# Attention probabilities turned by 32x32 blocks on VectorE and through device memory

### What does this kernel compute?

```python
scores = jnp.einsum('hnd,hmd->hnm', q2, k2) * scale + mask[None]
attn = jax.nn.softmax(scores, axis=-1)
out = jnp.einsum('hnm,hmd->hnd', attn, v2)
```

### What was edited?

TensorE's transposes go. ScalarE, in place of VectorE, normalises. VectorE turns each block of 32x32 within itself into `blocks`; one transfer writes `blocks` (128 partitions of 4,608 bytes, 576 KB) to device memory, and four transfers read it back with the blocks in their new places, over the head's own probabilities. ScalarE and VectorE then split the whole 128x1152 out of SBUF. The second head's product is run in the next pair, behind the K job. The splits of the values, of the mixed value and of the attention output move to GpSimd. Both transfers stand in SyncE's queue between the weight loads.

```diff
-            def turn_probs(j, h):
-                pe.wait_ge(prob_ready, j * 6 + (3 * h + 3))
-                for m in range(NT):
-                    for t in range(NT):
-                        last = pe.transpose(PS[:, TURN_BANKS[h][m], t * P:(t + 1) * P],
-                                            prob[:, h, t, m * P:(m + 1) * P], ident)
-                    last.then_inc(prob_turned, 1)
...
+            def blocks_out(j, h):
+                sp.wait_ge(block_ready, j * 6 + 3 * h + 3)
+                if j:
+                    sp.wait_ge(turned_in[h], 64 * j)
+                sp.dma_start(turn_dram[h], blocks).then_inc(block_out, 16)
+            def turned_back(j, h):
+                sp.wait_ge(block_out, 16 * (2 * j + h + 1))
+                for c in range(NQ):
+                    sp.dma_start(prob_flat[c * QUAD:(c + 1) * QUAD, h * NT * N:(h + 1) * NT * N].rearrange(
+                                     "j (a y) -> j a y", a=NQ),
+                                 turn_dram[h].rearrange("(a j) (c y) -> c j a y", a=NQ, c=NQ)[c]
+                                 ).then_inc(turned_in[h], 16)
...
+            for j in range(KB):
+                n = 13 + 4 * j
+                load_weights(*slot_use(n), weights[32 + n])
+                blocks_out(j, 0)
+                load_weights(*slot_use(n + 1), weights[33 + n])
+                turned_back(j, 0)
+                blocks_out(j, 1)
+                load_weights(*slot_use(n + 2), weights[34 + n])
+                turned_back(j, 1)
+                load_weights(*slot_use(n + 3), weights[35 + n])
...
+            def turned_hi(j, h):
+                act.wait_ge(turned_in[h], 64 * (j + 1))
+                act.wait_ge(pv_done, 2 * j + h)
+                act.activation(probT[0][:].rearrange("p m (a x) -> p a m x", a=NQ),
+                               prob_flat[:, h * NT * N:(h + 1) * NT * N].rearrange("p (a m x) -> p a m x", a=NQ, m=NT),
+                               ACT.Copy).then_inc(pT_hi, 1)
...
+                def normalise(h):
+                    act.wait_ge(recip_done, j * 2 + (h + 1))
+                    for t in range(NT):
+                        act.activation(prob[:, h, t, :], prob[:, h, t, :], ACT.Copy,
+                                       scale=rsum[:, h, t:t + 1]).then_inc(prob_ready, 1)
...
                 if j:
+                    turned_hi(j - 1, 1)
                 split_hi(*ahead[0])
+                split_hi(*ahead[1])
                 if j:
                     mix_hi(j - 1)
                 exps(0)
-                exps(1)
+                normalise(0)
                 if not last:
                     k2_hi(j + 1, rk)
-                split_hi(*ahead[1])
+                if j:
+                    pv_copy(j - 1, 1)
+                exps(1)
+                normalise(1)
+                split_hi(*ahead[2])
...
                 square(sq_k, 0, 7, rm)
+                turned_hi(j, 0)
+                split_hi(*ahead[3])
...
+                def turn_blocks(h):
+                    dve.wait_ge(block_out, 16 * (2 * j + h))
                     for t in range(NT):
+                        dve.wait_ge(prob_ready, j * 6 + 3 * h + t + 1)
+                        dve.transpose(blocks.rearrange("p (c m t i) -> p t m c i", c=NQ, m=NT, t=NT)[:, t],
+                                      prob[:, h, t, :].rearrange("p (m c i) -> p m c i", m=NT, c=NQ)
+                                      ).then_inc(block_ready, 1)
...
                 softmax_in(0)
+                if j:
+                    turned_lo(j - 1, 1)
                 softmax_in(1)
+                reciprocals(0)
                 split_weights(*ahead[0])
-                normalise(0)
...
+                turn_blocks(0)
                 if not last:
                     k2_lo(j + 1)
                 split_weights(*ahead[1])
+                if j:
+                    pv_sum(j - 1, 1)
+                reciprocals(1)
+                turn_blocks(1)
+                split_weights(*ahead[2])
...
                 if not last_pair:
                     column_job(*slot_use(rk), T1, 0)
+                    if j:
+                        pv(j - 1, 1)
+                pe.wait_ge(score_read, j * 6 + 7)
                 column_job(*slot_use(rq), xT, 1)
...
-                turn_probs(j, 0)
...
+                column_job(*slot_use(rv), xT, 1)
+                if not last_pair:
+                    pv(j, 0)
                 pe.wait_ge(sq_done, 2 * j + 2)
                 coefficients(j)
-                pv(j, 1)
```

More of the change, by code:

```diff
@@ L50 @@
 FIRST = 32
+QUAD = 32
+NQ = P // QUAD
 JOBS = 40
@@ L79, with score_bank @@
 BIAS_ROW = 96
[L82 to L89, removed]
+def score_bank(h, t):
+    return 1 if h and t == NT - 1 else 2 + 3 * h + t
 V2_BANKS = ((2, 3, 4), (5, 6, 7))
-C_BANKS = ((3, 4, 1), (0, 5, 2))
+C_BANKS = ((3, 4, 6), (0, 5, 2))
 E_BANKS = ((3, 2, 6), (0, 4, 5))
@@ L109, in gps_layer @@
         key_dram = nc.dram_tensor("key_dram", [CH, P], F32, kind="Internal").ap()
+        turn_dram = [nc.dram_tensor(f"turn{h}", [P, NT * N], F32, kind="Internal").ap() for h in range(2)]
         tables = [nc.dram_tensor(f"table{g}", [N * N, 1], F32, kind="Internal").ap() for g in range(STREAMS)]
@@ L137, in gps_layer @@
         attn_o = U[:, 3840:4224]
+        blocks = U[:, 4224:4224 + NT * N]
+        prob_flat = U[:, 0:2 * NT * N]
         q_part = [sb(f"q_{c}", [P, N], F32R) for c in ("hi", "lo")]
@@ L261, in gps_layer @@
         prob_ready = sem("prob_ready")
-        prob_turned = sem("prob_turned")
+        block_ready = sem("block_ready")
+        block_out = sem("block_out")
+        turned_in = [sem(f"turned_in{h}") for h in range(2)]
         pT_hi = sem("pT_hi")
@@ L354, in _ @@
                          ).then_inc(key_in[1], 16)
-            for r in range(JOBS):
-                load_weights(*slot_use(r), weights[32 + r])
-            for b in range(16):
+            def blocks_out(j, h):
[10 more added lines that the diff above has]
+                                 ).then_inc(turned_in[h], 16)
+            for r in range(13):
+                load_weights(*slot_use(r), weights[32 + r])
+            for j in range(KB):
[8 more added lines that the diff above has]
+                load_weights(*slot_use(n + 3), weights[35 + n])
+            for b in range(5, 16):
                 load_weights(*C_USES[b], weights[72 + b])
@@ L432, in _, with mix_lo, out_lo, values @@
                     mask_in if g else first_mask_in, 16)
-            pool.wait_ge(ql_ready, KB)
-            pool.dma_start(row_bo, rows[0:2, :].partition_broadcast(P)).then_inc(rows_in, 16)
-            pool.wait_ge(prob_turned, KB * 6)
+            def mix_lo(j):
+                pool.wait_ge(mh_ready, j + 1)
+                pool.tensor_tensor(T2[1][:, j, :], mix_v, T2[0][:, j, :].bitcast(F32),
+                                   ALU.subtract).then_inc(ml_ready, 1)
+            def out_lo(j):
+                pool.wait_ge(oh_ready, j + 1)
+                high, low = (T0[c][:, j, :].rearrange("p (t a i) -> p a t i", t=NT, a=NQ) for c in range(2))
+                pool.tensor_tensor(low, attn_o.rearrange("p (a t i) -> p a t i", t=NT, a=NQ), high.bitcast(F32),
+                                   ALU.subtract).then_inc(ol_ready, 1)
+            def values(j):
+                mine = v2_rows[:, :, j * P:(j + 1) * P].rearrange("p t (h d) -> p t h d", h=2)
+                pool.wait_ge(v_copied, 2 * NT)
+                if j:
+                    pool.wait_ge(pv_done, 2 * j)
+                pool.tensor_copy(vs[:, :, :, 0:HD], mine).then_inc(vh_ready, 1)
+                pool.wait_ge(vh_ready, j + 1)
+                pool.tensor_tensor(vs[:, :, :, HD:P], mine, vs[:, :, :, 0:HD].bitcast(F32),
+                                   ALU.subtract).then_inc(vs_ready, 1)
+            for j in range(KB):
+                if j:
+                    pool.wait_ge(vs_ready, j)
+                    mix_lo(j - 1)
+                    pool.wait_ge(ml_ready, j)
+                values(j)
+                if j:
+                    pool.wait_ge(vs_ready, j + 1)
+                    out_lo(j - 1)
+                    pool.wait_ge(ol_ready, j)
+                if j == KB - 1:
+                    pool.wait_ge(ql_ready, KB)
+                    pool.dma_start(row_bo, rows[0:2, :].partition_broadcast(P)).then_inc(rows_in, 16)
+            mix_lo(KB - 1)
+            pool.wait_ge(ml_ready, KB)
+            pool.wait_ge(pT_ready, KB * 2)
             pool.wait_ge(feat_ready, KB)
             pool.dma_start(x_rows, x.rearrange("(t p) d -> p t d", p=P)).then_inc(xr_in, 16)
+            out_lo(KB - 1)
+            pool.wait_ge(ol_ready, KB)
             pool.wait_ge(w_used[C_USES[15][0]], C_USES[15][1] + 2)
@@ L571, in pair @@
                 ahead = [slot_use(9 + 4 * j + n) for n in range(1, 5)]
-                def turned_hi(h):
-                    for t in range(NT):
-                        act.wait_ge(prob_turned, j * 6 + (3 * h + t + 1))
```

(112 more changed lines are left out.)

### What does the profiler show before the change?

How to read it: one execution, slowest core, us unless ns; L and a number is a source line. 1 busy time by engine, 2 the same in 40 slices (tenths; PEclk the granted TensorE clock), 3 DMA queues, 4 the chain that set the end, 5 groups by cost and what they waited for, 6 DMA issues and landing times.

```text
span 494.3 us, 7495 instructions
## 1 busy us (share of the span) xinstructions
PE 483.1 (98%) x2677; PEld 449.3 (91%) x2677; DVE 351.3 (71%) x852; ACT 243.2 (49%) x421; POOL 122.5 (25%) x144
## 2 busy tenths in 40 slices
PE   7989999999999998999999999999999999999996
PEld 5989999999998887999999999999998888888885
DVE  6969977667544339788879696968776794487285
ACT  3634333333322426575768586676755452144170
POOL 3136767778767610000000000000000000040100
PEclk9999999999999999999999999999999999999999
DMA  7887865666354380322222322224236834301363
GB/s 230 313 221 249 225 188 175 176 177 179 105 186 129 128 319 11 118 86 86 86 89 87 122 89 86 85 86 173 83 129 239 314 127 133 123 2 43 122 263 127
DMA packets 27529, 73.05 MB, mean 148 GB/s; under 512 B 6130, under 2 KB 10834, under 8 KB 27364
## 3 DMA queue, kind: packets, MB, share of 16 engines
q1 hardware_dynamic: 22084, 64.27, 40.0%
q0 software_dynamic: 4832, 7.45, 4.6%
q10 hardware_dynamic: 576, 0.85, 0.5%
HBM read 68.52 MB, written 4.03 MB: 147 GB/s over the span
## 4 chain that ended last, share of the span: by engine, by line
PE 91%; DMA 4%; issue 2%; DVE 1%; POOL 1%; ACT 0%; DVEq 0%; SPq 0%; POOLq 0%
PE PS L1186 34%; PE PS L1196 26%; PE PS L1191 17%; PE PS L1335 3%; PE PS L1325 3%; PE PS L1315 3%; PE PS L1464 1%; DMA key_dram<-V 1%; DMA U<-x 1%; DMA U<-key_dram 1%; DMA raw<-weights 1%; PE PS L1468 1%; POOL table L411 1%; DVE U L1162 1%; PE PS L1174 1%
## 5 line engine op out<-in xcount | busy, mean ns | idle before, releaser
L806 DVE TENSOR_TENSOR w_lo<-raw,w_hi 128x1024 fp32r<-128x1024 f32 x86 | 104.7, 1221 | 48.2 <-ACT w_hi L464 48.1
L464 ACT ACTIVATE w_hi<-raw 128x1024 fp32r<-128x1024 f32 x87 | 91.9, 1057 | 75.6 <-PE PS L1196 52.0
L422 POOL DMA_INDIRECT table<-evalue,where x96 | 103.5, 1078 | 46.6 <-issue 24.6
L1186 PE MATMUL PS<-xT_hi,w_hi 128*128 128x384 f32 x320 | 64.4, 343 | 2.4 <-issue 2.4
L1186 PE MATMUL PS<-xT_lo,w_hi 128*128 128x384 f32 x320 | 63.0, 338 | 0.0
L1191 PE MATMUL PS<-xT_hi,w_lo 128*128 128x384 f32 x320 | 61.9, 334 | 0.0
L1186 PEld LDWEIGHTS PS<-xT_hi,w_hi 128*128 128x128 f32 x320 | 55.7, 189 | 3.0 <-issue 3.0
L1186 PEld LDWEIGHTS PS<-xT_lo,w_hi 128*128 128x128 f32 x320 | 57.3, 191 | 0.0
L1191 PEld LDWEIGHTS PS<-xT_hi,w_lo 128*128 128x128 f32 x320 | 56.1, 188 | 0.0
L435 POOL DMA_DIRECT2D Q<-rows x1 | 0.6, 567 | 166.0 <-DVE q_lo L927 166.0
L1196 PE MATMUL PS<-w_hi,T_hi 128*128 128x512 f32 x144 | 40.1, 391 | 0.0
(11 more groups left out here) (242 smaller groups left out, 813.7 us busy)
## 6 DMA issues: line engine op xcount, KB each, us to landing
raw<-weights SPq DMA_DIRECT2D x84, 512.0 KB, 3.4
U<-key_dram SPq DMA_DIRECT2D x32, 192.0 KB, 4.1
mask<-weights SPq DMA_DIRECT2D x9, 512.0 KB, 5.3
table<-Q POOLq DMA_DIRECT2D x4, 576.0 KB, 9.8
V<-conv SPq DMA_DIRECT2D x4, 512.0 KB, 5.9
U<-table POOLq DMA_DIRECT2D x3, 576.0 KB, 7.3
table<-evalue,where POOLq DMA_INDIRECT x96, 4.1
U<-x POOLq DMA_DIRECT2D x1, 1536.0 KB, 7.8
```

Source lines behind the costliest of these rows:

```text
L422: pool.indirect_dma_start(tables[g], bass.IndirectOffsetOnAxis(ap=where[:, k:k + 1], axis=0), evalue[:, k:k + 1], None, bounds_check=N * N ...
L464: act.activation(w_hi[slot][:], raw[slot][:], ACT.Copy).then_inc(hi_ready[slot], 1)
L806: dve.tensor_tensor(w_lo[slot][:], raw[slot][:], w_hi[slot][:].bitcast(F32), ALU.subtract).then_inc(lo_ready[slot], 1)
L1186: pe.matmul(o, w_hi[slot][:, k * P:(k + 1) * P], src[part][:, k, :], start=(k == 0 and part == 0), stop=False)
```

### How long did it take before?

| | before |
|---|---|
| median of 3 runs | 496.91 us |
| profiled execution, its own time | 496.11 us |
| span of its profile | 494.3 us |
| granted TensorE clock, mean over the span | 0.995 |
| TensorE matmul busy | 483.1 us (98%) |
| VectorE busy | 351.3 us (71%) |
| ScalarE busy | 243.2 us (49%) |
| GpSimd busy | 122.5 us (25%) |
| chain that ended last, TensorE's share | 91% |
| split of a weight tile, 128x1024: ScalarE, VectorE | 1057 ns, 1221 ns |
| split of a turned 128x384 block, VectorE from PSUM | 545 ns |
| mask and maximum of a 128x384 block, VectorE from PSUM | 552 ns |

### What happened to the run time?

The kernel now needs 2.0% more time.

The changed kernel takes 505.53 us (median of 10 runs, 500.62 to 508.35) against 494.64 us for the kernel before (10 runs, 490.7 to 498.28). The ratio is 1.0203, 95% interval [1.0155, 1.0251]: slower by about 2%, with 2% itself inside the interval.

The account below looks back on a forecast made before the run. TensorE was taken to bound the pairs: 496.9 us less 14.4 us of transposes gives 482.5 us; the second head's loop through memory gives back 6 to 7 us, hence 489 us, range 480 to 507.

Parts of the forecast that it names:

- What TensorE is spared: In the pairs, sixteen groups of nine transposes leave TensorE, 0.90 us each, 14.4 us, all on the path setting the end.
- The added work of VectorE and ScalarE: Per pair of 21.3 us: ScalarE 19 to 20 us with six normalising passes, VectorE about 19 with 0.5 us block transposes.
- The size of the round trip: Writing and reading the second head's probabilities through memory: 3.7 us each, 7.4 together, plus one for the weight load between.
- The loop of the second head: From pair to pair through ScalarE's queue and memory: about 22.3 us, one more than TensorE needs, in seven pairs.
- The first head's product has some 2 us to spare: In each pair, the first head's product was said to have some 2 us of slack.
- seven equal pairs: The second head's loop exceeds TensorE's need by one us in seven pairs, giving back 6 to 7 us of the gain.
- The way to the other side: Transfers collide with weight loads or block transposes take double: pairs 24.5 us, lower TensorE clock, 508 us; slower by over 2% 0.26.

### Why was the prediction wrong?

It forecast 489 us, faster than before, and the kernel came to 505.5, 2.0% slower than before. The main cause of the outcome is that the probabilities' 576 KB writes and reads share the DMA engines, and one queue, with the 512 KB weight loads. With the transfers left out the kernel ran at 0.984 of the time before; with them, at 1.020. They cost 3.6%, some 18 us, more than the 13 to 14 us that TensorE is spared. A second loss, some 6 us by the traces, comes from the new order of the last pair of heads. The three together make the outcome: 13.6 spared, 18 and 6 lost, some 10 us slower; measured were 10.9.

**What TensorE is spared: right.** The prediction put the sixteen groups of transposes at 0.90 us each, 14.4 us, all of it on the path. With eight of nine transposes taken out of the kernel before, it took 483.15 us instead of 496.78, 13.6 us less. Without transfers the changed kernel's pairs take 21.05 us, where 21.3 was said.

**The added work of VectorE and ScalarE: right.** A block transpose of 128x384 was put at 0.5 us and took 548 ns. The Trainium skill, page "VectorE: DVE Perf Modes", section "The three transpose paths", says that VectorE transposes in blocks of 32x32 only. The changed kernel is built that way, with a write and four reads a head behind its block transposes, and no run here tries a larger block. ScalarE was put at 19 to 20 us of a pair and VectorE at about 19; in six pairs without transfers they are busy for 103.9 and 104.2 of 119 us, 18.4 a pair, and TensorE waits for neither.

**The size of the round trip: the step that failed first.** The loop of the second head was put at 13 to 14 us of work, which took 13.98 in the trace, and a trip through memory: "3.7 us for each, 7.4 together, and one more for the weight load between them". That took a landing time from a kernel whose DMA engines were a third busy, and put it into one where they are 94% busy over 10 us. The second head's write took 5.55 us, and from the issue of its read to ScalarE's first use it was another 4.6 us: 10.2 where 8.4 was said (9.7 in a second trace with all transfers). The six pairs between the first and the last came to 23.8 and 23.3 us each in the two traces instead of 22.3. Two runs show that it is the traffic in company and not the trip. With a quarter of the bytes and all issues and waits kept the kernel took 489.1 us; with the transfers whole, small pieces included, and the weight loads between them cut to a quarter it took 490.3. The Trainium skill, page "DMA: Bandwidth & Descriptors", section "Issuing engines are not separate DMA queues", states that transfers started by ScalarE, SyncE or GpSimd run on the same 16 DMA engines and interleave. The traces agree as to the sharing: the DMA engines' busy share over six pairs is 0.28 before, 0.60 after, and 0.43 or less where TensorE runs without a hole. No run tells the order within the queue from the sharing of bandwidth, since all these transfers stand in one queue.

**"The first head's product has some 2 us to spare": wrong.** In the changed kernel TensorE waited for it in most pairs, up to 2.4 us a time. The first read runs while the second head's write and two weight loads do, and in the pair that starts at 258.71 us ScalarE began to use it 20.2 us into the pair; with the weight loads cut to a quarter it did so after 16.1 us, and in that run TensorE waited for the product only once, 0.2 us. The prediction followed one loop and gave the other chain the undisturbed time.

**The last pair: missing.** The sum was made for seven equal pairs. In the last pair there is no weight job for a next pair's keys to cover the mask passes, and the mixer's q job shares a PSUM bank with a block of the second head's scores, so TensorE waits until VectorE has read both heads. The kernel before used another bank there. In the trace without transfers TensorE pauses for 3.93 us, until the sixth mask pass ends, does its next eight matmuls in 2.75 us in place of 1.66, and pauses again for 1.63 us; from the last pair's scores to the end that trace takes 148.38 us against 142.09 before. Another bank and order in that pair shortened it by 4.7 us in the trace; the timed median went from 488.6 to 486.7 us, within the uncertainty. With the transfers in place the stretch took 149.62 us in one trace and 153.45 in the other. So by the traces some 6 us of the loss stand in that stretch, 4.7 of them shown to be the order of one pair; the timed runs alone do not confirm the size. The first pair has a pause for its mask passes too, 4.8 us where the kernel before has 2.4; why it grew is not shown.

**The way to the other side was named, and its size was partly luck.** "The transfers collide with weight loads", 508 us, was written down as the strongest way, with a chance of 0.26 for a time slower by over 2%. The collision came, but the rest of that sum did not: it had pairs of 24.5 us and a lower clock in them, where the pairs took 23.3 to 23.8 us at a granted clock of 0.99. The last pair, which it did not name, made up the difference. The figures that would have raised its chance were in hand: sixteen times 2 x 576 KB is 18.9 MB more on top of 73.05 MB, all of it within the pairs, in bursts with their loads.

**GpSimd was no cause.** With its passes cut to a few columns the ratio stayed at 1.020. VectorE's weight split took up to 2.02 us beside such a pass and at most 1.26 us with the passes cut. The Trainium skill, page "SBUF — State Buffer", section "Summary: rules for kernel authors", warns that where a VectorE instruction has two SBUF inputs and a GpSimd instruction reads SBUF, the second to issue waits until the first is done. The trace agrees: that split started 0.08 us behind a GpSimd pass of 1.02 us and took 0.8 us more than its usual 1.22. Here it cost nothing that can be measured.

### What carries over to other kernels?

A step moved from a busy engine to memory has to be priced at the DMA load of the new kernel, with what else is in flight in the same microseconds, and not by a landing time from a quieter one: here the same write took 3.3 us in one place and 5.5 us in another of the same pair. Follow every chain that passes through the transfers, to each of its consumers, and price the first and the last iteration by themselves: a pass that other work covers in the middle of a loop may stand bare at its end. Where the ceiling is in doubt, thin out the work to be saved in the old kernel, as with one transpose of nine here; that gave nearly the whole gain on offer, 2.7%, for comparison with the price.

### What did the runs show of the hardware?

Cutting either of the two kinds of traffic to a quarter gave back nearly all that was lost (0.985 and 0.987 against 0.984 without the transfers, and 1.020 with both whole): the price of the transfers is far from proportional to their bytes, and it appeared in a kernel whose trace has the DMA engines 94% busy over 10 us. The landing of a write fell only from 3.7 to 2.6 us with a quarter of its bytes. Behind a pause of 3.9 us TensorE's next eight matmuls took 2.75 us in place of 1.66, at a granted clock of 0.53, close to the lower of its two levels of 1.2 and 2.4 GHz. In the changed kernel's stretch from 190 to 200 us, with 5.21 us busy, the mean granted clock was 0.70, between the two levels.
